# Last image's modes on two engines, interleaved last turns, early tap tables and 2 KB output pieces in a fused convolution and spectral-layer kernel

### Which function is being tuned?

```python
def reference(x, w9, wr, wi):
    x = x + conv9x9_depthwise(gn(x), w9)        # gn: (v - mean) / sqrt(var + 1e-5) per image and channel
    f = rfft2(gn(x), norm='ortho')[:, :, :32, :32]
    m = einsum('bixy,ioxy->boxy', f, wr + 1j * wi)
    full = zeros((16, 32, 128, 65), complex64)
    full[:, :, :32, :32] = m
    return x + irfft2(full, s=(128, 128), norm='ortho')
```

### What does the change do?

Five things change.

1. The tap tables (`spread`, `own`) are loaded ahead of the other tables, and the first matmul waits for them alone.
2. At the end of stage 1 the maximum of the weights is reduced in steps that stand behind the last x1 work instead of in front of it, and ScalarE and VectorE prepare the first weights before the last modes are there.
3. The last image's modes are scaled and split by VectorE for mode groups 0 and 1 (in two fused instructions) and by GpSimd for groups 2 to 7; the clearing of `xdiag` stands one place earlier on GpSimd; the wait for the x1 stores stands behind the first mixing group.
4. The last four turns are set among the first columns and rows of stage 3, two of the placements go to VectorE.
5. An output buffer holds four rows of two channels in each partition instead of two rows of four channels, so that a contiguous piece in DRAM is 2 KB instead of 1 KB; the row product is made of matmuls of half the output partitions and half the columns, twice in each direction (24 for each octet instead of 6).

```diff
-    hinv = [np.kron(np.eye(2), hh[:, e::2]) for e in range(2)]
+    hinv = np.concatenate([np.kron(np.eye(2), hh[:, e::4]) for e in range(4)], 1)
...
-        ob = wall[:, 0:NS * OCT * W].rearrange("p (k c e w) -> p k c e w", k=NS, c=OCT // 2, e=2)
+        ob = wall[:, 0:NS * OCT * W].rearrange("p (k c e w) -> p k c e w", k=NS, c=2, e=4)
...
-            return out.rearrange("b (t c o) (h e) w -> (b t) (o h) c (e w)", t=NOCT, o=2, e=2)[t]
+            return out.rearrange("b (t c o) (h e) w -> (b t) (o h) c (e w)", t=NOCT, c=2, e=4)[t]
...
+        def parts(eng, b, g0, g1, done, n):
+            src = mstage[:, g0:g1, :].rearrange("p g n -> p (g n)")
+            eng.tensor_tensor(src, src, own_1[:, 1:2].broadcast_to([P, (g1 - g0) * 2 * MODES]), ALU.mult).then_inc(done, 1)
+            eng.wait_ge(done, 2 * n + 1)
+            src = mstage[:, g0:g1, :].rearrange("p g (k n) -> p (g k) n", k=NK)
+            eng.tensor_copy(part(g0, g1, 0, b), src).then_inc(done, 1)
+            eng.wait_ge(done, 2 * n + 2)
+            eng.tensor_tensor(part(g0, g1, 1, b), src, part(g0, g1, 0, b), ALU.subtract).then_inc(s_ml if g0 == 0 else s_mg, 1)
...
+            sp.dma_start(tb[:, NB * P:], tabb[:, NB * P:]).then_inc(s_tsp, 16)
+            sp.dma_start(tb[:, 0:NB * P], tabb[:, 0:NB * P]).then_inc(s_tab, 16)
             sp.dma_start(t32[:, :], tab32).then_inc(s_tab, 16)
-            sp.dma_start(tb[:, :], tabb).then_inc(s_tab, 16)
...
+            pool.wait_ge(s_m, B)
+            pool.wait_ge(s_ns, SS * (B + 2))
+            parts(pool, B - 1, 2, G, s_mt, 0)
...
-            pe.wait_ge(s_const, NCONST)
-            pe.wait_ge(s_tab, 2 * 16)
+            pe.wait_ge(s_tsp, 16)
             pe.wait_ge(s_filt, 32)
             pe.matmul(ps_1[0][0:KB, 0:C * KS], spread, krow[:, :, :].rearrange("i c j -> i (c j)"),
                       start=True, stop=True).then_inc(s_kp, 1)
+            pe.wait_ge(s_const, NCONST)
+            pe.wait_ge(s_tab, 2 * 16)
...
-                if isinstance(b, int) and b == B and j == 0:
-                    pe.wait_ge(s_wm, 1)
-                    pe.wait_ge(s_nq, B + 1)
-                    pe.transpose(ps_st[0:1, 0:P], wpart[:, B:B + 1], ident32).then_inc(s_wt, 1)
-                    pe.wait_ge(s_wm, 3)
-                    pe.matmul(ps_st[:, P:P + 1], avg[0:1, :], wrow[0:1, 1:2], start=True, stop=True).then_inc(s_wt, 1)
...
+                if tail and j == 0:
+                    pe.wait_ge(s_wm, 1)
+                    pe.transpose(ps_1[0][0:1, 0:P], wpart[:, B:B + 1], ident32).then_inc(s_wt, 1)
+                if tail and j == 1:
+                    pe.wait_ge(s_wm, 3)
+                    pe.matmul(ps_1[0][:, P:P + 1], avg[0:1, :], wrow[0:1, 1:2], start=True, stop=True).then_inc(s_wt, 1)
...
-                    for n, (a, part) in enumerate(((0, 0), (1, 0), (0, 1))):
-                        mm = pe.matmul(ps_c2[i][k % 2][:, :], hinv[i][a], pcs[:, k % 2, part, :], start=n == 0, stop=n == 2)
+                    for e in range(2):
+                        for n, (a, part) in enumerate(((0, 0), (1, 0), (0, 1))):
+                            for half in range(2):
+                                mm = pe.matmul(ps_c2[i][k % 2][half * (P // 2):(half + 1) * (P // 2), e * 2 * W:(e + 1) * 2 * W],
+                                               hinv[2 * i + e][a],
+                                               pcs[:, k % 2, part, :].rearrange("p (c a w) -> p a c w", c=2, a=2)[:, half],
+                                               start=n == 0, stop=n == 2)
...
-            turn(G - 2, 0, 3)
-            for i in range(4):
-                turn(G - 1, 1, i)
-            pe.wait_ge(s_oa, 4 * G)
...
+            turn(G - 2, 0, 3)
+            turn(G - 1, 1, 0)
+            turn(G - 1, 1, 1)
+            pe.wait_ge(s_oa, 4 * G - 3)
             columns(0, 0)
-            octets(0)
+            turn(G - 1, 1, 2)
+            pe.wait_ge(s_ov, 1)
+            columns(1, 1)
+            turn(G - 1, 1, 3)
+            pe.wait_ge(s_oa, 4 * G - 2)
+            rows(0, 0)
+            columns(2, 0)
+            rows(1, 1)
+            pe.wait_ge(s_ov, 2)
...
+                if isinstance(b, int) and b == B and j == 3:
+                    act.wait_ge(s_wm, 6)
+                    act.wait_ge(s_wc, B)
+                    act.wait_ge(s_bn1, NSTEP * Q // 2)
+                    prepare(0, 0)
+                    prepare(0, 1)
...
-            dve.wait_ge(s_ml, B - 1)
-            split(dve, B - 1)
-            dve.wait_ge(s_bn1, NSTEP * Q // 2)
-            weights_low(0, 0)
+            dve.wait_ge(s_ns, SS * (B + 2))
+            dve.wait_ge(s_m, B)
+            centre(dve, B - 1)
+            dve.wait_ge(s_mc, B)
+            src = mstage[:, 0:2, :].rearrange("p g (k n) -> p (g k) n", k=NK)
+            dve.tensor_scalar(part(0, 2, 0, B - 1), src, own_1[:, 1:2], None, ALU.mult).then_inc(s_mh, 1)
+            dve.wait_ge(s_mh, 1)
+            dve.scalar_tensor_tensor(part(0, 2, 1, B - 1), src, own_1[:, 1:2], part(0, 2, 0, B - 1),
+                                     ALU.mult, ALU.subtract).then_inc(s_ml, 1)
             dve.wait_ge(s_ml, B)
             dve.wait_ge(s_d0, 1)
-            for i in range(4):
-                dve.wait_ge(s_st[i], 16 * (NSTEP // 4))
             fill(0, 0)
             group(0, 0)
+            dve.wait_ge(s_mg, 1)
```

More of the change, by code:

```diff
@@ L75, in constants @@
     g = [np.tile((part * times).T, (2, 1)) for part in (cos, -sin)]
-    tables = [np.concatenate(g, 0), hinv[0], hinv[1]]
+    tables = [np.concatenate(g, 0), hinv]
     highs = [t.astype(np.float16) for t in tables]
@@ L129, in build @@
         gw = [t16[:, 2 * P:3 * P], t16[:, 5 * P:6 * P]]
-        hinv = [[t16[:, (n + i) * P:(n + i + 1) * P] for n in (3, 6)] for i in range(2)]
+        hinv = [[t16[:, n * P + i * (P // 2):n * P + (i + 1) * (P // 2)] for n in (3, 6)] for i in range(4)]
         tb = sb("tb", [P, (NB + 1) * P + JB])
@@ L225, in build @@
         s_tab16 = sem("tables16_in")
+        s_tsp = sem("tap_tables_in")
         s_filt = sem("filters_in")
@@ L257, in build @@
         s_mc = sem("modes_centred")
-        s_mh = sem("modes_high")
+        s_mk = sem("modes_scaled_and_high")
+        s_mt = sem("last_modes_scaled_and_high")
+        s_mg = sem("last_modes_low_from_g2")
+        s_mh = sem("last_modes_high_to_g2")
         s_ml = sem("modes_low")
@@ L330, in split, with centre, part @@
             eng.wait_ge(s_ns, SS * (b + 3))
[L331 to L341, removed]
+            centre(eng, b)
+            eng.wait_ge(s_mc, b + 1)
+            parts(eng, b, 0, G, s_mk, b)
+        def centre(eng, b):
+            return eng.tensor_tensor(mstage[0:C, 0, 0:1], mstage[0:C, 0, 0:1], dc_1[0:C, :], ALU.add).then_inc(s_mc, 1)
+        def part(g0, g1, n, b):
+            return modes[:, g0:g1, :, n, :, :, :].rearrange("p g k y r b -> p b (g k) (y r)")[:, b]
+        def parts(eng, b, g0, g1, done, n):
[6 more added lines that the diff above has]
+            eng.tensor_tensor(part(g0, g1, 1, b), src, part(g0, g1, 0, b), ALU.subtract).then_inc(s_ml if g0 == 0 else s_mg, 1)
         block = ctx.enter_context(nc.Block())
@@ L396, in _ @@
                                  wst[:, :, :, :]).then_inc(s_wc, 1)
+                if b == B - 1:
+                    pool.wait_ge(s_x1, NQ * (B - 1))
+                    pool.memset(xdiag.rearrange("p k t y r q b -> p (k t y r q b)"), 0.0).then_inc(s_d0, 1)
                 if b:
                     split(pool, b - 1)
-            pool.wait_ge(s_x1, NQ * (B - 1))
-            pool.memset(xdiag.rearrange("p k t y r q b -> p (k t y r q b)"), 0.0).then_inc(s_d0, 1)
+            pool.wait_ge(s_m, B)
+            pool.wait_ge(s_ns, SS * (B + 2))
+            parts(pool, B - 1, 2, G, s_mt, 0)
             for i in range(4):
@@ L537, in step @@
                 if j == (1 if tail else 4):
-                    if tail:
-                        pe.wait_ge(s_wm, 4)
                     means(b, e)
@@ L567, in turn @@
                 pe.wait_ge(s_ol, NK * g + NK)
-                wait(pe, s_oa, 4 * g + i - 1)
+                if isinstance(g, int) and (g, i) == (G - 1, 3):
+                    pe.wait_ge(s_ov, 1)
+                else:
+                    wait(pe, s_oa, 4 * g + i - 1)
                 for n in range(C // 4):
@@ L644, in _, with prepare @@
                     deviations(-1)
+            def prepare(g, k):
+                m = NK * g + k
+                wait(act, s_mx, m - 3)
+                src = wturned[:, bass.ds(g * MODES + k * KYC, KYC), :, :].rearrange("p y r o -> p (y r o)")
+                act.activation(w16[:, k, 0, :, :, :].rearrange("p y r o -> p (y r o)"), src, ACT.Copy,
+                               scale=wscale[:, 0:1]).then_inc(s_wh, 1)
             def step(p, e, j, fast):
@@ L744, in group @@
                         place(g - 2, k + 2)
-            prepare(0, 0)
-            prepare(0, 1)
             act.wait_ge(s_ml, B)
@@ L751, in _ @@
```

(59 more changed lines are left out.)

10 lines of the change are left out of this document (removed).

### What did one profiled run look like?

The page is one execution under the profiler, slowest core; times in us unless marked ns, Lnnn a source line. Parts: engine busy times, 40 slices in busy tenths (PEclk is TensorE's granted clock), DMA queues, the critical chain, the costliest instruction groups (busy, mean ns, idle before and its releaser), DMA issues.

```text
span 690.0 us, 17837 instructions
## 1 busy us (share of the span) xinstructions
PE 595.9 (86%) x5819; PEld 448.7 (65%) x5819; DVE 503.1 (73%) x1278; ACT 446.3 (65%) x968; POOL 211.3 (31%) x149
## 2 busy tenths in 40 slices
PE   5999999999999999999999954989989777777730
PEld 3678787778777877878787734888865433333310
DVE  5597887889788878978897569999937555555530
ACT  3877787678767777777787635888777444444420
POOL 0101442334143414332443260000017554545440
PEclk9999999999999999999999995899999999999985
DMA  9367667766776777667763310000019999999999
GB/s 250 109 193 210 198 194 207 218 185 199 212 208 177 200 213 201 192 197 214 199 190 124 123 51 2 4 2 0 1 10 192 198 197 197 197 197 198 197 197 165
DMA packets 177200, 110.74 MB, mean 160 GB/s; under 512 B 4745, under 2 KB 176905, under 8 KB 177161
## 3 DMA queue, kind: packets, MB, share of 16 engines
q1 hardware_dynamic: 143369, 76.70, 39.0%
q0 software_dynamic: 33792, 33.56, 30.7%
HBM read 43.13 MB, written 67.11 MB: 160 GB/s over the span
## 4 chain that ended last, share of the span: by engine, by line
PE 56%; DMA 20%; DVE 9%; issue 6%; ACT 4%; POOL 1%; DVEq 1%; POOLq 0%; SPq 0%; ACTq 0%
DMA out_dram<-wall 19%; PE banks L484 18%; PE banks L493 16%; PE banks L515 9%; PE banks L522 4%; PE banks L451 4%; DVE arena L953 2%; DVE arena L955 2%; ACT arena L641 2%; DVE arena L960 2%; POOL out_dram L410 1%; PE banks L458 1%; DVE arena L941 1%; DVE wall L1005 1%; PE banks L436 1%
## 5 line engine op out<-in xcount | busy, mean ns | idle before, releaser
L656 ACT ACTIVATE arena<-banks,bias_x,norm 128x128 f32<-128x128 f32 x512 | 193.4, 463 | 77.1 <-PE banks L484 75.9
L484 PEld LDWEIGHTS banks<-arena 128*128 128x128 f32 x1024 | 125.0, 191 | 38.3 <-issue 37.3
L484 PE MATMUL banks<-arena 128*128 128x128 f32 x1024 | 140.7, 280 | 0.8 <-ACT arena L641 0.8
L410 POOL DMA_DIRECT2D out_dram<-wall x64 | 82.3, 1286 | 177.2 <-DVE wall L1005 167.9
L493 PE MATMUL banks<-arena 128*128 128x128 f32 x1024 | 135.5, 275 | 0.9 <-ACT arena L656 0.8
L902 DVE TENSOR_TENSOR arena<-arena,banks 128x512 f32<-128x512 f32 x128 | 87.0, 680 | 54.6 <-PE banks L493 53.6
L493 PEld LDWEIGHTS banks<-arena 128*128 128x128 f32 x1024 | 124.6, 192 | 2.0 <-issue 1.0
L609 PE MATMUL banks<-wall,t 128*128 128x512 f16 x384 | 93.8, 380 | 36.5 <-DVE wall L999 36.5
L907 DVE BATCH_NORM_STATS2 stats<-arena 128x6 f32<-128x256 f32 x256 | 98.0, 425 | 4.4
L836 DVE BATCH_NORM_STATS2 stats<-arena 128x6 f32<-128x256 f32 x256 | 93.8, 417 | 0.8 <-DMA arena<-in_x_dram 0.8
L774 ACT ACTIVATE wall<-banks,wout 128x512 f32<-128x512 f32 x64 | 44.0, 688 | 75.7 <-DMA out_dram<-wall 74.0
(11 more groups left out here) (92 smaller groups left out, 710.3 us busy)
## 6 DMA issues: line engine op xcount, KB each, us to landing
arena<-in_x_dram SPq DMA_DIRECT2D x64, 512.0 KB, 5.3
out_dram<-arena SPq DMA_DIRECT2D x128, 256.0 KB, 3.5
out_dram<-wall POOLq DMA_DIRECT2D x64, 512.0 KB, 19.7
arena<-in_w_real_dram SPq DMA_DIRECT2D x32, 128.0 KB
arena<-in_w_imag_dram SPq DMA_DIRECT2D x32, 128.0 KB
tb<-in_tables_band_dram SPq DMA_DIRECT2D x1, 711.0 KB, 4.6
t<-in_tables_dram SPq DMA_DIRECT2D x1, 256.0 KB, 6.1
t<-in_tables_dram SPq DMA_DIRECT2D x1, 176.0 KB, 2.5
```

The lines of the kernel that those rows point to most:

```text
L410: pool.dma_start(out_oct(t), ob[:, k, :, :, :].rearrange("p c e w -> p c (e w)"), accum_op=ALU.add).then_inc(s_os[k], 16)
L484: mm = pe.matmul(ps_1[j % 2][:, q * P:(q + 1) * P], xs[:, e, c, :], tband[:, 0, c, :], start=True, stop=True)
L656: ac = act.activation(v[:, j % 2, q, :], ps_1[j % 2][:, q * P:(q + 1) * P], ACT.Identity, bias=bias_x[:, e, c:c + 1], scale=norm[:, e, 1, ...
```

### How fast was the old version?

| | |
|---|---|
| time, median of 3 | 693.98 us (693.4 to 695.22) |
| profiled execution | 691.72 us, span 690.0 us, granted TensorE clock 0.962 |
| busy share of the span | PE 86%, VectorE (DVE) 73%, ScalarE (ACT) 65%, GpSimd (POOL) 31% |
| first mixing matmul (L561) | at 417.87 us |
| first output transfer (L410) | at 513.97 us |
| the 64 output transfers | 33.56 MB in 33792 packets on the software queue |
| in the chain that ended last | PE 56%, DMA 20% (19% of it out_dram<-wall) |

### Faster or slower?

Run time went down by 1.7%.

| | before | changed |
|---|---|---|
| median time, 4 executions of each | 694.5 us (693.4 to 695.22) | 682.66 us (682.54 to 683.0) |
| ratio | | 0.9831, 95% interval 0.9816 to 0.9846 |
| profiled execution | 691.72 us, span 690.0 | 682.77 us, span 681.1 |
| granted TensorE clock | 0.962 | 0.962 |
| software queue | 33792 packets | 17408 packets |

The account below looks back on a forecast made before the run. Bounds: tables delaying the first matmul, a chain of small steps from the last x1 step to mixing, then the adding DMA at 197 GB/s. Sum: 694.0 - 10.4 - 10 (transfers) = 673.6, predicted 674 us, range 658 to 686.

Parts of the forecast that it names:

- the last modes' split: Between VectorE's split and mixing, 6.95 us: a quarter of the elements, two fused instructions and prepared weights leave 2.5, so -4.5 us.
- the output transfers: Last stage, 64 transfers of 2.66 us, 170 us: half as many pieces save 6%, -10 us; 0 or 15% would not surprise.
- outer bound of 15%: Output transfers: a saving of 15% would not surprise, and at that point TensorE's own pace begins to limit.
- The feared loss: Last stage: 24 half matmuls not running in pairs, an octet about 3.2 us, TensorE-bound at 205 us, about 718 us; slower 0.04.
- The weights' maximum: End of stage 1: the last product's addition no longer waits behind the weights' maximum (400.69 to 402.52), about -1.8 us.
- The start: Kernel start: the spreading matmul of 1.29 us no longer stands behind the band tables, about -1.3 us.
- The handover: Between the stages: only the last group's first placement stands before the first columns, so the first transfer comes earlier, about -2.8 us.
- the four parts ahead of the output: Start, end of stage 1, last modes' split and between the stages: -1.3, -1.8, -4.5 and -2.8, together -10.4 us.

### Why was the prediction right in its direction and wrong in most of its terms?

The forecast was 674 us with a range of 658 to 686. The measured 682.66 us is inside, 8.7 us above the centre. Every term of the sum was too large, all to the same side, so that the total lies in the range by the range's width. One term, the last modes' split, counted the work of two engines as going on side by side, and it does not.

**The main cause of the gain is the size of the pieces in the output transfers.** With the transfers of the kernel before cut into pieces of 2 KB and nothing else changed (the same bytes, which then land at wrong places of their octet), the time falls from 693.06 to 685.69 us. With the output part alone put back to 1 KB pieces and six full row matmuls, the changed kernel rises from 682.66 to 689.33. From the first transfer to the end the last stage is bound by the adding DMA. It moves 197 GB/s with 1 KB pieces and 206 with 2 KB, the latter with the half and with the full matmuls in front of it; the stage takes 176.0 and 176.3 us in two profiles with 1 KB, and 168.8 to 169.8 in five with 2 KB. An octet of 0.52 MB takes 2.66 and 2.54 us, over 16 engines 83 ns for a piece of 1 KB and 159 ns for one of 2 KB. If a piece has one price for itself and one for its bytes, these are 7.5 ns for each piece and 75.6 ns for each KB. The prediction took 6% of the transfers' time, -10 us. The step that was mis-sized is this term: an octet takes 4.4% less, which is 6.7 to 8 us of the total. The trace of before had one piece size in this queue and could not separate the two prices, as the prediction said. It also tied its outer bound of 15% to TensorE's pace; by its own figures, 1.9 us of TensorE in 2.66 us, that limit is at 28%. The Trainium skill, page Perfetto Trace Analysis, section DMA Optimizations, says that DMAs under 2 KB have a significant overhead each and that going on to 4 or 8 KB can help dramatically. The direction agrees; here the second doubling, 4 KB pieces on the kernel before, gave 211 GB/s and 10.0 us in all, 2.6 us more than the first.

**The feared loss did not come.** The strongest way to a slower kernel was that half-width matmuls would not run side by side, 3.2 us an octet. (From the row product's busy time, 93.8 us over 64 octets, a doubling would have made it 1.9 + 1.5 = 3.4.) 24 of them take 1.50 us where six full ones took 1.46, though they have twice as many columns to go through in all, 24 x 256 for 6 x 512. So two halves ran at a time. The pace of the octets was still 1.98 us instead of 1.74 at the start of the stage, which the 2.54 us of the DMA hide. The Trainium skill, page TensorEngine Tiling (Array Packing), section Key Properties, says that tiles of the array operate independently and multiply in parallel; the trace agrees with 1.50 us for 24 matmuls of 256 columns.

**The last modes' split was the term that failed most: -4.5 us predicted, -0.9 measured.** The prediction gave VectorE a quarter of the elements and counted GpSimd's three quarters as free, having a whole mixing group to finish in. The two do not run together. VectorE's two instructions took 2.01 and 1.72 us beside GpSimd and 0.49 and 0.76 us when GpSimd was made to wait, 2.5 us of pure waiting. In front of them VectorE's first small instruction started 0.88 us after the last modes' eviction beside GpSimd's scaling (0.83 us), and 0.10 us after it in the two kernels where GpSimd wasn't at work: 0.8 us more. With GpSimd's share moved behind VectorE's, its three instructions each held up one of VectorE's fills (0.84, 1.90 and 1.79 us for 0.2 to 0.3). With VectorE alone doing all of it in 1.30 and 2.36 us, mixing starts 5.75 us after the last modes' eviction, against 6.61 in the changed kernel and 7.52 before. So the division between the engines took 0.9 us back of what this part brought. The rest is, by the timelines, the two fused instructions in place of a scaling, a conversion and a difference (0.69, 1.24 and 2.31 us), and the first weights' low part (0.75 us), which no longer stands between the split and the first fill; the two were not run apart. Even without any waiting the 2.5 us that the prediction left from the split to the mixing were too few: 0.49 and 0.76 us and the 1.74 us of the four fills make 3.0. The Trainium skill, page SBUF — State Buffer, section Who interferes with whom, says that GpSimd's ports are VectorE's second pair, that a VectorE instruction with two inputs in this memory contends with a GpSimd instruction that reads it, and that where the pair is held for a whole instruction the other "**fully blocks**". The trace agrees in the main: VectorE's two instructions end 0.29 and 0.09 us after GpSimd's. That is less than the 0.49 and 0.76 us they take alone, so they were let go somewhat before the end that the profile gives for GpSimd, whose spans are rough. A reader of the trace mostly sees no wait: the blocked time is counted as busy time of the VectorE instruction.

**The weights' maximum: -1.8 us predicted, -0.5 measured.** The last addition did come about 1.8 us earlier in its place. The step that failed is that the prediction let this saving reach the mixing unchanged. A VectorE instruction of 64 elements took 1.81 us instead of 0.22 while GpSimd split the modes of image 14, the last but one; TensorE, in order, waited behind it with the statistics' product (1.57 us idle) and so did the product of the last modes. Before the change the instruction came at a later point of that GpSimd work and was hardly touched:

```profile
405.18 0.22 DVE L847 SCALAR_TENSOR_TENSOR dev<-dev 128x64 f32<-128x64 f32 x1
```

That is 0.4 us before the end that the profile gives for GpSimd's instruction (405.62). With the split of image 14 held until the statistics were done the VectorE instruction took 0.21 us, two others took 1.73 and 2.10 us instead of 0.19 and 0.74, and the last modes' eviction waited 2.95 us for the end of the split: the total stayed at 682.25. The gain in one place was met by a shared resource in the next.

**The start: -1.3 us predicted, about -0.9 measured, +0.25 in the two profiles.** The spreading matmul itself starts 3.2 us earlier, but the first copy of the band columns starts only 0.85 us earlier, at 10.76 us instead of 11.61, and over all profiles 0.75 us earlier (10.64 to 11.08 in five with the new order of the tables, 11.54 to 11.61 in three with the old). The step that failed: the prediction had nothing else in front. VectorE takes up the spreading product behind two instructions that need another table, which is there at 7.08 us (6.90 before), so the copy of the product starts at 7.38 us for 8.22. Beyond that, TensorE's pace doubles at a moment that varies from run to run. These are ScalarE's copies of the band columns in the changed kernel:

```profile
10.76 0.92 ACT L668 COPY arena<-banks 128x448 f32<-128x448 f32 x1 [8.39 <-PE banks L484]
...
12.25 0.92 ACT L668 COPY arena<-banks 128x448 f32<-128x448 f32 x1 [0.57 <-PE banks L484]
...
15.01 10.30 ACT L668 COPY arena<-banks 128x448 f32<-128x448 f32 x13 [0.35 <-PE banks L484]
```

and in the same kernel with the output part put back:

```profile
12.16 11.83 ACT L663 COPY arena<-banks 128x448 f32<-128x448 f32 x15 [0.51 <-PE banks L484]
```

Copies 1.49 us apart wait for TensorE; the run without pauses begins at 15.01 in one and at 12.16 in the other, 13.11 in the kernel before. In three profiles with the old order of the tables stage 1 starts at 27.04, 27.41 and 27.82 us, in five with the new one at 25.94, 26.25, 26.33, 26.79 and 27.29: means of 27.42 and 26.52, 0.9 us apart, with a spread about as large within each group. One profile of each was not enough to read a term of this size.

**The handover: -2.8 us predicted, -1.4 measured** (96.10 us to 94.66 from the first mixing matmul to the first transfer; 94.6 to 94.7 in the four other kernels that have this part). The first columns do start right behind the placement they need, at 504.41 us; before they stood behind all of them:

```profile
508.86 1.07 PE L600 MATMUL banks<-t,arena 128*128 128x128 f16 x16 [1.10 <-ACT arena L725]
```

The first octet's second float16 part, made from them, is ready at 506.38. The step that failed is that the prediction had only the first placement in front of the first rows. Half of the row product goes into accumulator banks that the turns still use, so it waits for the third placement, which ScalarE ends at 508.16, and starts at 508.21. What is turned for that placement was there at 506.07 us, but ScalarE works in order and has the second octet's conversion in front of it, for which it waited until 506.66. By the timeline some 1.0 us of the missing 1.4 lies there; no run has the two exchanged.

In sum, the four parts ahead of the output gave 3.7 us where 10.4 were forecast, and the transfers 7 to 8 where 10 were.

### What carries over to other kernels?

Elementwise work moved from VectorE to GpSimd is not parallel work where VectorE meanwhile copies, scales or combines arrays of on-chip memory: price it as a sum unless a trace shows a VectorE instruction of that form beside a GpSimd one with its time unchanged, and look for small VectorE instructions with large busy times. Where an adding DMA bounds a stage, lengthen its contiguous pieces, even at the price of more and smaller matmuls in front of it as long as they stay faster than the DMA (here 1.98 us an octet against 2.54); expect the gain of a price per piece only, which shrinks with each doubling. A step of a serial chain that is shortened exposes the next shared thing, so follow the chain to its end in the new order before adding the saving to the sum.

### What did the runs show of the hardware?

- The adding DMA (512 KB, DRAM target) moved 197, 206 and 211 GB/s with pieces of 1, 2 and 4 KB: 83, 159 and about 311 ns a piece on each of 16 engines.
- The exclusion between VectorE and GpSimd moves whole waits between instructions: 2.5 us of waiting in the changed kernel, and 0.6 + 1.6 + 1.5 us on other instructions when the order was changed. It doesn't touch every form: beside GpSimd's conversion of 2.41 us in the changed kernel, VectorE's addition with one input in TensorE's accumulators took 0.69 us and two of its statistics instructions together 0.77, as they do elsewhere (0.69 and 0.77).
- At the start of the kernel TensorE's weight loads for the band columns go from 0.34 to 0.19 us each, and its products from 1.49 to about 0.75 us, at a moment between about 12 and 15 us that differs between profiles of the same code. The granted clock is shown as 1.00 over all of it. The factor of two is that of TensorE's two levels (1.2 and 2.4 GHz), but the clock row does not show it, so the cause stays open.
- Near the end of stage 1 the product of the last modes took 1.94 us in one profile and 3.63 in another, at a granted clock of 0.57 there (1.00 is the upper of the two levels, 0.50 the lower):

```profile
405.00:409.00 4.00, 3.73 (x10) 0.77 (x9) 2.10 (x7) 1.76 (x4) 0.00 (x0) 0.57 0.01 2
```

  That is the window of the kernel with VectorE alone; the changed kernel shows 1.00 there. TensorE stood idle for 1.57 us just before in both, and in two other kernels, of which one shows 1.00 and one 0.59: the same pause was followed by either level. A term of 1.7 us can come and go with it.
